# A graph network with routed experts on one core: an earlier tile map, transposed weights, x in parts, and a drain behind the scatters

**Trace summary.** One profiled execution on the slowest core, in us unless ns is written; L12 is line 12 of the kernel. 1 busy time (PEld: TensorE's weight loads), 2 busy tenths in 40 slices (PEclk: granted clock), 3 DMA queues, 4 the chain that ended last, 5 costly groups with the idle time before them and its releaser, 6 DMA issues.

```text
span 863.1 us, 15761 instructions
## 1 busy us (share of the span) xinstructions
PE 797.2 (92%) x4554; PEld 661.3 (77%) x4554; DVE 729.6 (85%) x2311; ACT 522.9 (61%) x1032; POOL 484.4 (56%) x496
## 2 busy tenths in 40 slices
PE   5999999999999999999999999978989999999191
PEld 4777787887887887788788788757889999998030
DVE  5889989989989998998998998985867888877298
ACT  5776776685685776676577667645335554554154
POOL 3365528536635643733842753542777777777454
PEclk9999999999999999999999999988989999999596
DMA  9224101300300210210120100022233444331483
GB/s 350 88 74 170 50 1 38 110 1 29 119 1 23 83 44 13 81 56 4 56 89 1 35 17 1 26 53 60 79 86 101 123 114 112 96 95 58 148 297 141
DMA packets 56222, 67.40 MB, mean 78 GB/s; under 512 B 8833, under 2 KB 37421, under 8 KB 56012
## 3 DMA queue, kind: packets, MB, share of 16 engines
q1 hardware_dynamic: 47344, 49.42, 19.0%
q0 software_dynamic: 8704, 16.93, 5.5%
q10 hardware_dynamic: 92, 0.04, 0.0%
HBM read 44.12 MB, written 23.28 MB: 78 GB/s over the span
## 4 chain that ended last, share of the span: by engine, by line
PE 79%; DVE 11%; DMA 3%; issue 2%; ACT 2%; POOL 1%; SPq 1%; POOLq 0%; ACTq 0%; DVEq 0%
PE bank L577 10%; PE bank L579 10%; PE bank L578 10%; PE bank L604 8%; PE bank L607 8%; PE bank L797 5%; PE bank L624 4%; PE bank L761 3%; PE bank L677 2%; PE bank L678 2%; PE bank L664 2%; PE bank L750 2%; PE bank L749 2%; PE bank L645 2%; PE bank L752 2%
## 5 line engine op out<-in xcount | busy, mean ns | idle before, releaser
L458 POOL TENSOR_TENSOR halves<-h,halves 128x512 fp32r<-128x512 f32 x80 | 103.8, 1297 | 194.7 <-ACT halves L819 194.0
L473 POOL DMA_INDIRECT dispatched<-payload,slots x128 | 130.5, 1020 | 48.7 <-issue 35.1
L871 ACT ACTIVATE r_sb<-bank,bias_rz 128x512 f32<-128x512 f32 x80 | 54.8, 685 | 113.1 <-PE bank L579 113.1
L925 ACT ACTIVATE adj_raw<-bank 128x512 f32<-128x512 f32 x72 | 43.0, 597 | 104.7 <-PE bank L752 99.4
L819 ACT ACTIVATE halves<-bank 128x256 fp32r<-128x256 f32 (+1 forms) x188 | 92.9, 515 | 10.0 <-PE bank L769 9.0
L577 PE MATMUL bank<-halves,w_hh_hi 128*128 128x512 f32 x240 | 95.3, 397 | 1.4 <-POOL halves L458 1.4
L579 PE MATMUL bank<-halves,w_hh_hi 128*128 128x512 f32 x240 | 95.0, 396 | 0.0
L578 PE MATMUL bank<-halves,w_hh_lo 128*128 128x512 f32 x240 | 94.8, 395 | 0.0
L451 POOL TENSOR_TENSOR norm<-norm,exponent 128x4 f32<-128x4 f32 x48 | 62.2, 1295 | 56.1 <-DVE norm L975 32.5
L604 PE MATMUL bank<-edges_all,halves 128*128 128x512 f32 x320 | 89.7, 402 | 0.0
L887 ACT ACTIVATE n_sb<-t_sb,cols 128x256 f32<-128x256 f32 x160 | 72.6, 501 | 25.0 <-DVE t_sb L1158 24.4
(11 more groups left out here) (230 smaller groups left out, 2300.0 us busy)
## 6 DMA issues: line engine op xcount, KB each, us to landing
adj_raw<-in_adj SPq DMA_DIRECT2D x16, 1024.0 KB, 5.3
adj_raw<-dispatched SPq DMA_DIRECT2D x120, 65.0 KB
payload<-in_L_ffn_w SPq DMA_DIRECT2D x8, 512.0 KB, 4.0
edges_all<-result SPq DMA_DIRECT2D x16, 256.0 KB, 3.4
x<-in_x SPq DMA_DIRECT2D x1, 3584.0 KB, 18.3
dispatched<-payload,slots POOLq DMA_INDIRECT x128, 2.4
adj_raw<-result SPq DMA_DIRECT2D x8, 256.0 KB, 4.2
payload<-result SPq DMA_DIRECT2D x8, 256.0 KB, 4.3
```

Of the source, the lines that this page charges most:

```text
L458: pool.tensor_tensor(h_lo[s], h[s][:, :], h_hi[s].bitcast(FP32), ALU.subtract).then_inc(h_lo_ready, 1)
L473: pool.indirect_dma_start(out=dispatched[:, :], out_offset=bass.IndirectOffsetOnAxis(ap=slots[s][:, n:n + 1], axis=0), in_=payload[s][:, n ...
```

**Starting point.**

| | before |
|---|---|
| time, median of 3 runs | 864.37 us (861.93 to 864.75) |
| profiled execution: its own time / span in the trace | 864.85 us / 863.1 us |
| TensorE (PE) matmul | 797.2 us, 92% |
| VectorE (DVE) | 729.6 us, 85% |
| ScalarE (ACT) | 522.9 us, 61% |
| GpSimd (POOL) | 484.4 us, 56% |
| chain that ended last | PE 79%, DVE 11%, DMA 3%, issue 2%, ACT 2% |

**Reference program.**

```python
A = (adj != 0); h = layernorm(x)
for l in range(5):
    m = h @ weight[l]
    agg = einsum('bij,bid->bjd', A, m)
    h = gru(agg, h, w_ih, w_hh, b_ih, b_hh)      # r, z, n gates
x = x + h * nodemask
t = layernorm(x)
vals, idx = top_k(t @ gate_w + gate_b, 2)        # 16 experts
moe = sum(softmax(vals) * (relu(t @ w1[idx] + b1) @ w2[idx] + b2))
x = x + layernorm(t + moe) * gamma + beta
```

**Change tried.** The first map now covers 72 tiles by the counts of all groups but the last two, and is made in steps 2 to 7 of that group; SyncE then loads rows, and the first two pairs of tiles are transposed and split in step 8. The expert pipeline starts at pair 0 without its two lead-in rounds; the layer norm, gate, routing and row scatters of the last group move into later pairs. The GNN weights, biases and the mask come transposed from the host, and TensorE's transposes of them go; layers 3 and 4 of the fused weights are split during the first steps. `x` is loaded in four parts in place of two: one for each batch of the first group, one for the second group, later the rest. ScalarE loads a function table early. GpSimd drains behind the result scatters.

```diff
-    EARLY = (K * (B - S) * N - E * (P - 1)) // P // (2 * SLOTS) * (2 * SLOTS)
+    EARLY = (K * (B - 2 * S) * N - E * (P - 1)) // P // (2 * SLOTS) * (2 * SLOTS)
...
-        xs_hi, xs_lo = ([halves[:, 1, i, q * 2 * P:(q + 1) * 2 * P] for q in range(2)] for i in (0, 1))
+        xs_hi, xs_lo = ([halves[:, 0, i, q * 2 * P:(q + 1) * 2 * P] for q in range(2)] for i in (0, 1))
...
-        EARLY_MAP, MAP_STEP, EARLY_TAKE = {(7, "a"): (0, 1), (7, "b"): (2, 3)}, 8, (8, "b")
-        LAST_T, LAST_GATE, LAST_COUNT, LATE_MAP = {0: 0, 3: 1}, {1: 0, 4: 1}, {2: 0, 5: 1}, 9
-        LAST_VECTOR = {-2: ["stats 1"], -1: ["moments 1"],
-                       1: ["logits 0", "chosen 0"], 2: ["places 0", "slots 0"],
-                       4: ["logits 1", "chosen 1"], 5: ["places 1", "slots 1", "ends"],
-                       6: ["map 0"], 7: ["map 1"], 8: ["map 2", "map 3"], 9: ["map"]}
-        LAST_NORM, LAST_COPY, LAST_WEIGHT = {-1: 0, 1: 1}, {0: 0, 3: 1}, {2: 0, 5: 1}
-        LAST_SEND = {-1: (0, 0, 8), 3: (1, 0, 4), 5: (1, 4, 8)}
+        EARLY_MAP = {(2, "b"): (0,), (3, "a"): (1,), (4, "a"): (2,), (4, "b"): (3,)}
+        MAP_STEP, MAP_COPY, EARLY_TAKE, FIRST_ROWS = 5, (6, "b"), (7, "a"), 8
+        LAST_T, LAST_GATE, LAST_COUNT, LATE_MAP = {8: 0, 12: 1}, {9: 0, 13: 1}, {11: 0, 15: 1}, 19
+        LAST_VECTOR = {2: ["stats 0"], 3: ["moments 0"], 4: ["stats 1"], 5: ["moments 1"],
+                       9: ["logits 0"], 10: ["chosen 0"], 11: ["places 0", "slots 0"],
+                       13: ["logits 1"], 14: ["chosen 1"], 15: ["places 1", "slots 1", "ends"],
+                       16: ["map 0"], 17: ["map 1"], 18: ["map 2", "map 3"], 19: ["map"]}
+        LAST_RSTD = {1: 0, 3: 1}
+        LAST_NORM, LAST_COPY, LAST_WEIGHT = {6: 0, 9: 1}, {8: 0, 12: 1}, {11: 0, 15: 1}
+        PAD_ROUND = EARLY // (2 * SLOTS) - 1
+        LAST_SEND = {11: (0, 0, 4), 13: (0, 4, 8), 15: (1, 0, 4), 17: (1, 4, 8)}
...
-            for p in range(-2, PAIRS + 2):
+            for p in range(PAIRS + 2):
                 unit(p)
...
-            sp.dma_start(x1[:, 0:S * C, :], x[:, 0:S * C, :]).then_inc(loaded_x0, 16)
-            sp.dma_start(r_sb[:, :].rearrange("p (l e) -> p l e", l=4), weight[0:4, :, :].rearrange("l d e -> d l e")).then_inc(loaded_weights, 16)
...
+            for s in range(S):
+                sp.dma_start(x1[:, s * C:(s + 1) * C, :], x[:, s * C:(s + 1) * C, :]).then_inc(loaded_x0[s], 16)
...
-            sp.dma_start(x1[:, S * C:, :], x[:, S * C:, :]).then_inc(loaded_x, 16)
+            sp.dma_start(x1[:, S * C:2 * S * C, :], x[:, S * C:2 * S * C, :]).then_inc(loaded_next_x, 16)
...
+            sp.dma_start(x1[:, 2 * S * C:, :], x[:, 2 * S * C:, :]).then_inc(loaded_x, 16)
...
-                sp.wait_ge(row_sent[s], (G - 1) * C * K * 16)
+                sp.wait_ge(row_sent[s], (G - 2) * C * K * 16)
             load_slots(0, False)
...
             sent(G - 1)
-            for s in range(S):
-                rstd2_of(G - 1, s)
...
+                if p in LAST_RSTD:
+                    rstd2_of(G - 1, LAST_RSTD[p])
                 if p in LAST_SEND:
                     send_rows(G - 1, *LAST_SEND[p])
...
             for u in range(SLOTS):
                 pool.wait_ge(res_sent[u], PAIRS // SLOTS * 2 * 16)
+            pool.drain()
...
-            pe.wait_ge(loaded_weights, 64)
-            for i in range(3):
-                pe.transpose(ps_in[:, i * D:(i + 1) * D], w_ih_raw[:, i, :], ident[:, :])
-                last = pe.transpose(ps_hn[:, i * D:(i + 1) * D], w_hh_raw[:, i, :], ident[:, :])
-            for l in range(L):
-                last = pe.transpose((ps_r if l < 4 else ps_z)[:, (l % 4) * D:(l % 4 + 1) * D], weight_raw[l], ident[:, :])
-            last.then_inc(w_transposed, 1)
...
+                if last and k == FIRST_ROWS:
+                    pe.wait_ge(slots_ready, B - 2)
+                    for n in range(2):
+                        transpose_rows(n)
...
+            pe.wait_ge(loaded_weights, 32)
+            for l in range(L - 1):
+                fuse(l)
+            pe.wait_ge(ident_ready, 1)
             transpose_prepared(0, 0)
-            pe.wait_ge(w_copied, 4)
...
+            pe.wait_ge(edges_ready[0], 1)
+            aggregate(0, 0, 0)
+            pe.wait_ge(w_lo_ready, 3)
+            hidden_gates(0, 0)
...
+            def transpose_rows(n):
+
+                u = n % SLOTS
+                pe.wait_ge(slot_loaded[u], (n // SLOTS + 1) * (2 * 16))
+                if n >= 2:
+                    pe.wait_ge(xs_lo_ready, n)
+                for j in range(2):
+                    last = pe.transpose(ps_xs(n)[:, j * P:(j + 1) * P], slot[u][:, j, 0:D], ident[:, :])
+                last.then_inc(xs_t_done, 1)
...
+                if p == 1:
+                    pe.wait_ge(x1_ready, G * S - 1)
+                    for half in range(2):
+                        transpose_h((G * ST - 1, S - 1), half)
...
+            act.dma_start(w_ihT, w_ih).then_inc(loaded_weights, 16)
+            act.dma_start(weightT, weight).then_inc(loaded_weights, 16)
+            act.dma_start(w_hhT, w_hh).then_inc(loaded_hidden, 16)
...
+            act.wait_ge(consts_set, 4)
+            act.activation(table[:, :], exponent[:, 0:1], ACT.Sigmoid)
+            act.wait_ge(loaded_hidden, 16)
+            copy(w_hh_hi[:, :], w_hhT).then_inc(w_hi_ready, 1)
+            fused_hi(0)
             prep_norm(0, 0)
...
+    laid["L0_gnn_weight"] = np.asarray(inputs["L0_gnn_weight"]).transpose(2, 0, 1)
+    for name in ("L0_gnn_w_ih", "L0_gnn_w_hh"):
+        laid[name] = np.asarray(inputs[name]).T
```

More of the change, by code:

```diff
@@ L32, in build @@
     D = x.shape[2]
-    L = weight.shape[0]
+    L = weight.shape[1]
     E, _, F = w1.shape
@@ L74, in build @@
         pad = sb("pad", [P, ROW])
-        rows = sb("rows", [2 * 3 + B * C, P])
         cols = sb("cols", [P, 2 * 3 + B * C])
@@ L151, in build @@
         room = [adj_raw[q][:, 1:4, :].rearrange("p c n -> p (c n)") for q in range(2)]
-        out_room = [r_sb, z_sb, n_sb, t_sb, xfT, d_sb]
+        out_room = [r_sb, z_sb, n_sb, t_sb, sb("more_room", [P, N]), d_sb]
         slot = [room[u % 2][:, u // 2 * 2 * ROW:(u // 2 + 1) * 2 * ROW].rearrange("p (j r) -> p j r", j=2) for u in range(SLOTS - 2)]
@@ L156, in build @@
         hid = [adj_raw[q][:, 0, :].rearrange("p (j f) -> p j f", j=2) for q in range(2)]
-        xs_hi, xs_lo = ([halves[:, 1, i, q * 2 * P:(q + 1) * 2 * P] for q in range(2)] for i in (0, 1))
-        hid_hi = [halves[:, 1, 2, :], agg_hi[:, :]]
-        hid_lo = [halves[:, 1, 3, :], agg_lo[:, :]]
+        xs_hi, xs_lo = ([halves[:, 0, i, q * 2 * P:(q + 1) * 2 * P] for q in range(2)] for i in (0, 1))
+        hid_hi = [halves[:, 0, 2, :], agg_hi[:, :]]
+        hid_lo = [halves[:, 0, 3, :], agg_lo[:, :]]
         y_room = [edges_all[:, i * N:(i + 1) * N].bitcast(FP32) for i in range(8)] + [adj_raw[0][:, i, :] for i in range(4)]
@@ L167, in build @@
         norm3 = [sb(f"norm3{q}", [P, C, 2]) for q in range(RING)]
[L169 to L173, removed]
+        table = sb("table", [P, 1])
+        first_room = w2_parts[:, E * FC - 8:E * FC, :, :].rearrange("p c i d -> p (c i d)").bitcast(FP32)
+        weightT = first_room[:, 0:L * D].rearrange("p (l d) -> p l d", l=L)
+        w_ihT = first_room[:, L * D:(L + 3) * D]
+        w_hhT = first_room[:, (L + 3) * D:(L + 6) * D]
         raw = [payload[0][:, :, :, :].rearrange("p c k r -> p (c k r)")[:, 0:1024],
@@ L179, in build, with ps_xs @@
         w2_flat = w2_parts[:, :, :, :].rearrange("p c i d -> p (c i d)")
-        fused_bank = [ps_t, ps_in, ps_post, ps_r, ps_z]
+        fused_bank = [ps_r, ps_z, ps_t, ps_post, ps_post]
         ps_y = bank[0:RING]
-        ps_up, ps_hid, ps_down, ps_xs = bank[0:2], bank[2:4], bank[4:6], bank[6]
+        ps_up, ps_hid, ps_down = bank[0:2], bank[2:4], bank[4:6]
+        def ps_xs(n):
+            return bank[7 if n == 1 else 6][:, 0:2 * P]
         loaded_weights = sem("loaded_weights")
+        loaded_hidden = sem("loaded_hidden")
         loaded_rows = sem("loaded_rows")
         loaded_consts = sem("loaded_consts")
-        loaded_x0 = sem("loaded_x0")
+        loaded_x0 = [sem(f"loaded_x0{s}") for s in range(S)]
+        loaded_next_x = sem("loaded_next_x")
         loaded_x = sem("loaded_x")
@@ L194, in build @@
         ident_ready = sem("ident_ready")
-        w_transposed = sem("w_transposed")
-        w_copied = sem("w_copied")
         w_fused = sem("w_fused")
@@ L207, in build @@
         ht_hi_ready, ht_lo_ready = sem("ht_hi_ready"), sem("ht_lo_ready")
-        stat1_ready, aggr1_ready, norm1_ready, rstd1_ready, xn_ready = (sem(n) for n in ("stat1_ready", "aggr1_ready", "norm1_ready", "rstd1_ready", "xn_ready"))
+        stat1_ready, aggr1_ready, norm1_ready, rstd1_ready = (sem(n) for n in ("stat1_ready", "aggr1_ready", "norm1_ready", "rstd1_ready"))
+        xn_ready = [sem(f"xn_ready{s}") for s in range(S)]
         prep_t_done, h_copied = sem("prep_t_done"), sem("h_copied")
```

(192 more changed lines are left out.)

**Forecast.** Bound by weight transposes and evacuations in the head and GpSimd's scatters in the expert stage, with the final stage unchanged: 864.4 - 5 (head) - 14 (earlier scatters) = about 845 us, range 836 to 855 us.

**After the run.** Faster: a run takes 1.5% less time than it did.

| | before | after |
|---|---|---|
| time, median | 864.20 us (861.93 to 864.75, 4 runs) | 850.61 us (848.69 to 851.83, 4 runs) |
| profiled execution: its own time / span | 864.85 / 863.1 us | 848.69 / 846.9 us |

The ratio is 0.9845, with a 95% interval of 0.9825 to 0.9865: 13.6 us less. The profiled execution of after is the fastest of its four, and that of before lies above its four, so the two traces are 16.2 us apart where the medians are 13.6 us apart.

A forecast was written before the change was run, and what follows sets the result against it.

The forecast's parts named there:

- Main cause: Expert stage: GpSimd's 160 scatters, 1.29 us apart, set its end although TensorE is nearly always busy; the change starts them earlier.
- two reasons: Start of GpSimd's scatters: eight row scatters behind layer norm, gate and routing came first; after, two pairs are already split.
- The head: Start of the kernel: without weight transposes and copies, hidden gates start at about 14 us, 5 us earlier than 19.46 us.
- The expert part: Expert stage: result scatters can start at about 582 us and the scatters end at about 794 us, 14 us earlier.
- The length of the stream: GpSimd in the expert stage: 206 us for 160 scatters, some 3 us of layer norm work and 3 us of holes.
- The way to the other side: Map and first rows delay the last GNN group, 16 row scatters hold back slots: 867 us; chance of slower 0.04.
- The drain: GpSimd behind the result scatters, before the final stage of some 55 us: adds under 1 us.
- The chances: Whole kernel's time: faster 0.93, same 0.03, slower 0.04.

**Why the prediction was right in direction and cause, and 6 us too large.**

- **Main cause: GpSimd's scatters set the end of the expert stage, and they start earlier.** The prediction said that a stream of 160 scatters on GpSimd, 1.29 us apart, sets the end of the expert stage although TensorE is nearly always busy there, and that the change starts this stream earlier without shortening it. The traces have it so. The stream took 211.2 us before (from the start of the first scatter at 596.00 us to that of the last at 807.19 us) and 211.4 us after (from 580.03 to 791.46 us), so it ends 15.7 us earlier in traces that are 16.2 us apart; the medians are 13.6 us apart. With 7.03 us of matmuls added to TensorE in the expert stage of after the time stayed the same, 849.4 us against 850.6 us. With half of the result scatters taken away it fell to 835.9 us, about 14 us less. Both were tried on the kernel after only; that GpSimd set the end before as well rests on the trace, where TensorE's last matmul came at 796.92 us. The Trainium skill ("DMA: Bandwidth & Descriptors", section "SWDGE vs HWDGE vs iDMA") says that for a DMA issued from GpSimd a program on GpSimd's own cores computes the descriptors; the trace is in line with that, in that most scatters of 128 rows keep GpSimd busy for 0.95 to 1.04 us, and the next one starts 0.30 us later.
- **Why the stream starts earlier: the first results are ready earlier.** The prediction named two reasons: eight row scatters that waited for routing stood in front, and the first pairs of tiles weren't prepared. The traces bear out the second. Before, VectorE finished the first results at 596.24 us, no earlier than the row scatters could start (596.00 us), so nothing ready stood behind them. After, it finished them at 579.14 us, 17.1 us earlier: the graph stage ended 3.7 us earlier, TensorE's first pair followed it directly (from 568.88 us on in place of 580.26 us), and the first results came 10.3 us behind that start in place of 16.0 us. How much of this last difference the moved routing gave wasn't tried.
- **The head, forecast as 5 us.** The head's edits alone gave 4.35 us (3.2 to 7.3 us by the interval). The prediction wanted ScalarE's normalisation and VectorE's edges to set the start of the hidden gates, at 14 us. They started at 15.03 us, and something else set it: VectorE normalises the second batch (2.13 us) before it splits the second fused weight, and TensorE waited for that. Of the 4.4 us at the hidden gates 3.7 us were left at the end of the graph stage.
- **The expert part, forecast as 14 us; this is the term that was mis-sized.** The expert stage's edits alone gave 9.2 us (7.9 to 11.8 us by the interval). In the trace of that kernel the forecast points were met closely: the first result scatter at 583.03 us, where 582 us was forecast, and the last at 794.68 us, where the sum gave 794 us for the end of the stream. The last scatter is 12.5 us earlier than the old one at 807.19 us, so some 1.5 us of the 14 us are missing in the trace. The rest, from 12.5 us to the 9.2 us of the medians, lies between the executions: the profiled one of before is 1.7 us above the median of that comparison, and that of the expert part alone, 851.29 us, is 2.7 us below its own. Where the slower executions lose their time wasn't profiled and stays open.
- **The length of the stream came out partly by luck.** The forecast was 160 × 1.29 = 206 us, 3 us of layer norm work and 3 us of holes, 212 us in all; 211.4 us were measured. The layer norm work took 3.1 us. The holes aren't there (some 0.5 us); in their place stand 1.8 us behind the first scatter and some ten scatters that took up to 1.5 us. For the same two reasons the stream before, which had no layer norm work in it, took 211.2 us and not 206 us.
- **The way to the other side didn't open, but one half of it may be there.** The forecast rival was that 16 row scatters in the middle hold back the slots. TensorE waits 6.1 us for rows after, 3.7 us before, with one wait of 4.0 us. The rows that ended that wait were loaded from 656.40 us on, behind result scatters of 652.22 and 653.51 us, and these stood behind four row scatters from 647.16 us on; that there is no wait without them wasn't tried. The wait doesn't set the end, because GpSimd is busy in that time, and GpSimd sets the end.
- **The drain, forecast under 1 us.** GpSimd's first work of the final stage starts 3.5 us after VectorE has its input ready (802.65 against 799.18 us), before 0.2 us (815.16 against 814.98 us). From the first load of results to the end of the span it takes 53.3 us after and 53.7 us before, so the end shows no loss. That the drain causes the 3.5 us wasn't tried.
- **The chances.** The time fell by 1.55%, clear of its interval, so faster was right in that sense. If a change under 2% counts as the same, the 0.93 for faster was too sure: the range itself reached up to 855 us, 1.1% less.

**What to carry to other kernels.**

A busy share doesn't name the bound of a stage: TensorE, busy for 92% of the time that the stream of scatters took, was held by an engine at 76%, whose gaps of 0.30 us stood between its scatters in every run and were no room. Look for the engine whose work runs without a hole up to the transfer that starts the next stage, and ask when the input of its first instruction is ready. Here it was the first results that had to come earlier, by preparing the first pairs during the stage before and moving the routing behind them; the order of the scatters alone could not have helped, since no result was ready when the row scatters started. When an experiment delays one engine, read in the trace what else stood behind it before the time is taken as an answer.

**What the runs showed of the hardware that was not expected.**

- **More matmuls can cost nothing, and in the traces TensorE even ended earlier with them.** With 7.03 us of added matmuls its last matmul of the stage came at 784.42 us, without them at 785.57 us, in one trace each. Busy time, granted clock and DMA of stretches, first two of 20 us and two shorter ones of after, then the two of 20 us with the added matmuls (start:end, length, busy us and count of PE, PEld, DVE, ACT and POOL, PEclk, DMA share, GB/s):

```profile
640.00:660.00 20.00, 14.72 (x123) 13.50 (x122) 12.63 (x34) 7.79 (x17) 15.18 (x16) 0.97 0.32 94
660.00:680.00 20.00, 19.13 (x143) 17.97 (x142) 13.23 (x37) 7.49 (x17) 15.43 (x16) 0.86 0.43 124
660.00:665.00 5.00, 5.00 (x26) 4.84 (x25) 1.55 (x5) 1.03 (x3) 3.79 (x4) 0.50 0.43 123
666.00:680.00 14.00, 13.13 (x113) 12.19 (x112) 11.27 (x32) 5.63 (x13) 10.68 (x11) 1.00 0.41 120
```
```profile
640.00:660.00 20.00, 20.00 (x172) 19.09 (x171) 13.53 (x38) 8.98 (x20) 15.20 (x16) 1.00 0.34 95
660.00:680.00 20.00, 17.18 (x141) 15.38 (x139) 13.99 (x38) 8.12 (x18) 15.35 (x16) 1.00 0.44 124
```

  After the wait of 4.0 us that ends at 659.67 us, TensorE is granted the lower of its two levels, 1.2 GHz (0.50), from 660 to 665 us, where 26 matmuls take 5.00 us; from 666 us on it has the upper one, 2.4 GHz (1.00), and 113 take 13.13 us. So over the 20 us, 19.13 us of busy time hold 143 matmuls. With the added work there is no such wait, the clock stays at 1.00, and 17.18 us hold 141. So the wait of 4 us cost TensorE about 2 us more than itself, which the added work took away again.
- **The second scatter of the stream comes late.** In after it starts 3.07 us behind the first (580.03 to 583.10 us, 2.08 us of it "issue"), and the next ones follow at 1.30 and 1.29 us. The stream before shows the same, 3.19 us (596.00 to 599.19 us, 2.16 us of it "issue"). In both GpSimd had been idle for 11 to 13 us. In the graph stage of before, a row scatter at 546.58 us that followed other work of GpSimd by 0.17 us had its next one 1.34 us later. What causes the difference wasn't tried.
